# List rows of 129 floats without the base; the base stored to the output per group, routed rows added there by accumulating scatters

## What was changed

A list row holds 129 floats: the normalised token and its number. DVE adds the shared network's result to `res` in place for every group, and SP stores the base of each group to the output: 12 inside the loop over groups, 4 between the first loads of routed tiles. The output scatters carry `compute_op=ALU.add`, so they add to what the output holds. Rows of padding get rows of their own behind the tokens in a larger output (2944 rows of zeros, cut off after the kernel), in place of a number out of bounds. POOL makes the padding for all of them at group step 6, and SP stores it at step 8. DVE's output step of a tile is a copy in place of an addition. At the end one group is read back, and two stores follow.

```diff
-ROW = 2 * D + 1
+ROW = D + 1
-LATE = 4
+IN_LOOP = NG - 4
+SPARE_PAIRS = 2
+SPARES = 2 * SPARE_PAIRS + SINGLES
+PADS = E + SPARES
+DUMMIES = PADS * P
@@ SP
+            def store_base(g):
+                if g == NG - 1:
+                    sp.wait_ge(T.res_ready, NG)
+                else:
+                    sp.wait_ge(T.acc_ready, g + 1)
+                sp.dma_start(out_v[:, group(g), :], res[:, group(g), :]
+                             ).then_inc(T.base_stored if g < IN_LOOP else T.late_stored, 16)
...
+                if 0 <= i - 4 < IN_LOOP:
+                    store_base(i - 4)
+                if i == 8:
+                    sp.wait_ge(T.padding_ready, 2)
+                    sp.dma_start(out[TOK:TOK + DUMMIES, :].rearrange("(q p) d -> p q d", p=P), pads[:, :, 0:D]
+                                 ).then_inc(T.dummies_zero, 16)
+                    sp.dma_start(rows[LIST_ROWS:LIST_ROWS + SPARES * P, :].rearrange("(q p) c -> p q c", p=P),
+                                 pads[:, E:PADS, :]).then_inc(T.spares_padded, 16)
...
             for k in range(PERIOD - 1):
                 load_tile(tile(0, k), pairs_first[k])
+            store_base(NG - 1)
+            store_base(NG - 4)
+            store_base(NG - 3)
             sp.wait_ge(T.single_tables, 1)
             for k in range(PERIOD - 1, RING):
                 load_tile(tile(0, k))
+            store_base(NG - 2)
...
-            for k in range(LATE):
-                sp.dma_start(b4(y_late[k]), out_v[:, group(NG - 1 - k), :]).then_inc(y_read[k], 16)
+            sp.dma_start(b4(y_last), out_v[:, group(NG - 1), :]).then_inc(T.last_read, 16)
@@ POOL
+            def pad_rows():
+                nc.gpsimd.memset(padding[:, :], 0.0).then_inc(T.padding_ready, 1)
+                pool.wait_ge(T.padding_ready, 1)
+                nc.gpsimd.iota(pads[:, :, D].bitcast(I32), [[P, PADS]], base=TOK, channel_multiplier=1
+                               ).then_inc(T.padding_ready, 1)
...
             for i in range(2, NG):
-                if i >= 4:
-                    to_lists(i - 4)
+                to_lists(i - 2)
                 rstd2(i - 1)
-                if is_late(i - 2):
-                    to_lists(i - 2)
+                if i == 6:
+                    pad_rows()
...
-                            out_rows, bass.IndirectOffsetOnAxis(ap=row_in[t.slot][:, j, 2 * D:ROW].bitcast(I32), axis=0),
-                            row_out[t.slot][:, j * D:(j + 1) * D], None, bounds_check=TOK - 1, oob_is_err=False
-                        ).then_inc(scattered[t.slot], 16)
+                            out, bass.IndirectOffsetOnAxis(ap=row_in[t.slot][:, j, D:ROW].bitcast(I32), axis=0),
+                            row_out[t.slot][:, j * D:(j + 1) * D], None, bounds_check=TOK + DUMMIES - 1,
+                            oob_is_err=True, compute_op=ALU.add).then_inc(scattered[t.slot], 16)
+            pool.wait_ge(T.base_stored, IN_LOOP * 16)
+            pool.wait_ge(T.late_stored, (NG - IN_LOOP) * 16)
+            pool.wait_ge(T.dummies_zero, 16)
             run_routed(pool, slot)
@@ ACT
-            for k in range(1, LATE):
-                act.wait_ge(T.late_based, k)
-                act.dma_start(out_v[:, group(NG - 1 - k), :], b4(y_late[k])).then_inc(T.y_stored, 16)
@@ DVE
-                into = res[:, group(g), :] if is_late(g) else staged(g)[:, :, 0:D]
-                nc.vector.tensor_tensor(into, res[:, group(g), :], b4(bank[1][:, :]), ALU.add).then_inc(T.acc_ready, 1)
+                nc.vector.tensor_tensor(res[:, group(g), :], res[:, group(g), :], b4(bank[1][:, :]), ALU.add).then_inc(T.acc_ready, 1)
...
-                nc.vector.tensor_tensor(row_out[t.slot][:, j * D:(j + 1) * D], row_in[t.slot][:, j, 0:D],
-                                        bank[5 + j][:, 0:D], ALU.add).then_inc(T.r_out, 2 if is_single(t) else 1)
+                nc.vector.tensor_copy(row_out[t.slot][:, j * D:(j + 1) * D], bank[5 + j][:, 0:D]
+                                      ).then_inc(T.r_out, 2 if is_single(t) else 1)
...
-            add_base(0, T.last_based)
-            add_base(1, T.late_based)
-            dve.wait_ge(T.last_based, 1)
+            dve.wait_ge(T.last_read, 16)
             for j in range(G):
                 dve.wait_ge(T.last_down, j + 1)
                 at = slice(j * D, (j + 1) * D)
-                nc.vector.tensor_tensor(y_late[0][:, at], y_late[0][:, at], bank[LAST_BANKS[j]][:, 0:D], ALU.add
+                nc.vector.tensor_tensor(y_last[:, at], y_last[:, at], bank[LAST_BANKS[j]][:, 0:D], ALU.add
                                         ).then_inc(T.last_out, 1)
-            for k in range(2, LATE):
-                add_base(k, T.late_based)
```

More of the change, by code:

```diff
@@ L26 @@
 TILES = PAIRS + SINGLES
-ROW = 2 * D + 1
+ROW = D + 1
 PAD_TILES = TOK // R + 1
-LIST_TILES = E * PAD_TILES + 1
+LIST_ROWS = E * PAD_TILES * R
 RING = 8
@@ L42 @@
 LAST_BANKS = (1, 5, 6, 7)
-NOWHERE = 4 * TOK
+SPARE_PAIRS = 2
+SPARES = 2 * SPARE_PAIRS + SINGLES
+PADS = E + SPARES
+DUMMIES = PADS * P
 SIDE_PADS = 2
@@ L79, in halves @@
     return range(first, first + HALVES[i])
-def is_late(g):
-    return g >= NG - LATE
 def xattn_moe(nc, x, ctx_t, keys_in, values_in, w1s, w2s, w3s, W1, W2, W3, out):
     x_v = x.rearrange("b p d -> p b d")
-    out_v = out.rearrange("b p d -> p b d")
-    out_rows = out.rearrange("b p d -> (b p) d")
-    rows = nc.dram_tensor("token_rows", (LIST_TILES * R, ROW), F32).ap()
+    out_v = out[0:TOK, :].rearrange("(b p) d -> p b d", p=P)
+    rows = nc.dram_tensor("token_rows", (LIST_ROWS + SPARES * P, ROW), F32).ap()
     with ExitStack() as stack:
@@ L116, in xattn_moe @@
         numbers = sb("numbers", [P, B], I32)
-        padding = sb("padding", [P, ROW])
+        padding = sb("padding", [P, PADS * ROW])
         oh = [sb(f"oh{i}", [P, G, E], BF16) for i in range(2)]
@@ L205, in xattn_moe @@
                   for i in range(RING)]
-        y_late = [spent[:, k * G * D:(k + 1) * G * D] for k in range(LATE)]
+        y_last = spent[:, 0:G * D]
+        pads = padding[:, :].rearrange("p (q c) -> p q c", c=ROW)
         out_at = 2 * F + RING * 2 * ROW
@@ L227, in xattn_moe @@
         n2_ready n2T_ps hi_ready lo_ready gate_ps up_ps gelu_done inner_ready down_ps acc_ready
-        id_staged zero_acc lists_full pads_ready pair_rows pair_experts single_tables padded
+        id_staged lists_full pads_ready pair_rows pair_experts single_tables padded
         xT_ps x_hi x_ready s_turn_ps w12_copied w3_copied r_up_ps r_gelu r_inner r_down_ps r_out
-        last_based late_based last_down last_out y_stored
+        base_stored late_stored dummies_zero padding_ready spares_padded last_read last_down last_out y_stored
         act_passed dve_passed pool_passed""".split()
@@ L239, in xattn_moe @@
         scattered = [sem(f"scattered{i}") for i in range(RING)]
-        y_read = [sem(f"y_read{i}") for i in range(LATE)]
         def b4(ap, w=D):
@@ L283, in single_no, with rows_at, pad @@
             return SINGLES - 1 if t.slot % PERIOD != PERIOD - 1 else t.lap * (RING // PERIOD) + t.slot // PERIOD
[L285 to L290, removed]
+        def rows_at(table, engine, top):
+            return nc.values_load_multi_w_load_instructions(table, engines=[engine], min_val=0, max_val=top)[1]
+        def pad(queue, e, row):
+            queue.dma_start(rows[bass.ds(row, P), :], pads[:, e, :]).then_inc(T.padded, 16)
         first = RING + 2
@@ L346, in _ @@
                         load_half(n)
+                if 0 <= i - 4 < IN_LOOP:
[6 more added lines that the diff above has]
+                                 pads[:, E:PADS, :]).then_inc(T.spares_padded, 16)
             sp.dma_start(w3[:, 0:E * NK * D].rearrange("p (s d) -> p s d", d=D),
                          W3.rearrange("e (k p) d -> p (e k) d", p=P)).then_inc(T.w3_loaded, 16)
-            for j in range(2):
-                pad(sp, E * PAD_TILES * R + j * P)
             sp.wait_ge(T.pads_ready, 1)
-            for row in rows_at(pad_i[0:1, SIDE_PADS:E], mybir.EngineType.SP):
-                pad(sp, row)
+            for e, row in enumerate(rows_at(pad_i[0:1, SIDE_PADS:E], mybir.EngineType.SP, LIST_ROWS), start=SIDE_PADS):
+                pad(sp, e, row)
             def load_tile(t, row=None):
                 if row is None:
-                    row = sp.value_load(to[0:1, bass.ds(entry(t), 1)], min_val=0, max_val=(LIST_TILES - 1) * R)
+                    top = LIST_ROWS + (SPARES - (1 if is_single(t) else 2)) * P
+                    row = sp.value_load(to[0:1, bass.ds(entry(t), 1)], min_val=0, max_val=top)
                 if later_than(t, RING):
@@ L367, in _ @@
             sp.wait_ge(T.pair_rows, 1)
-            pairs_first = rows_at(to[0:1, 0:PERIOD - 1], mybir.EngineType.SP)
-            sp.wait_ge(T.padded, (E + 2) * 16)
+            pairs_first = rows_at(to[0:1, 0:PERIOD - 1], mybir.EngineType.SP, LIST_ROWS + (SPARES - 2) * P)
+            sp.wait_ge(T.spares_padded, 16)
```

(38 more changed lines are left out.)

## What the kernel has to compute

```python
x = x + cross_attention(ctx_1024, ctx_1024, layernorm(x))     # 64 x 128 x 128
h = layernorm(x).reshape(-1, 128)
geglu = lambda h, w1, w2, w3: gelu(h @ w1) * (h @ w2) @ w3    # 128 -> 512 -> 128
idx = argmax(h @ Wg, axis=-1)                                 # one of 8 experts per token
shared = geglu(h, w1s, w2s, w3s)
final = sum over e of where(idx == e, geglu(h, W1[e], W2[e], W3[e]), 0)
out = x + shared + final
```

## Where the time went without the edit

| | before |
|---|---|
| time, median of 3 runs | 451.61 us (451.17 to 452.58) |
| time of the profiled execution; its span | 451.88 us; 450.0 us |
| mean granted TensorE clock | 0.984 |
| busy share of the span | PE 93%, DVE 64%, ACT 59%, POOL 55% |
| PE busy in 80:100, 200:220, 220:240 us | 20.00, 18.46, 17.23 us |
| PE busy in 275:425 us (routed tiles) | 150.00 of 150 us |
| PE busy in 436:450 us (the end) | 6.62 of 14 us |
| DMA busy in 20:240, 240:255, 275:425, 436:450 us | 0.31, 0.60, 0.25, 0.54 |
| list scatters, POOL | 64, 1003 ns each, 2.9 us from issue to landing |
| output scatters, POOL | 71, about 0.97 us each, 2.5 us to landing (2.1 to 4.2) |
| loads of a pair of tiles (257 KB) | 2.8 us to landing |

### Profiler output for the unedited kernel

The page is one execution under the profiler, slowest core; times in us unless marked ns, Lnnn a source line. Parts: engine busy times, 40 slices in busy tenths (PEclk is TensorE's granted clock), DMA queues, the critical chain, the costliest instruction groups (busy, mean ns, idle before and its releaser), DMA issues. The chain is left out here.

```text
span 450.0 us, 10181 instructions
## 1 busy us (share of the span) xinstructions
PE 419.8 (93%) x3116; PEld 382.3 (85%) x3116; DVE 289.3 (64%) x819; ACT 263.6 (59%) x475; POOL 246.5 (55%) x388
## 2 busy tenths in 40 slices
PE   5778998999999999999889899999999999999993
PEld 4566887888888889787777899999999999999983
DVE  2666766678666676576567666757667666666553
ACT  2437564756566565656543376767666766767720
POOL 6786587667867787767674024433434433434330
PEclk9969999999999999999989999999999999999998
DMA  8122231334123422364125332223223223221006
GB/s 252 52 71 85 85 82 55 82 108 106 42 71 109 109 66 69 82 194 134 66 95 141 92 114 76 89 58 96 63 87 94 61 82 86 69 83 42 13 19 189
DMA packets 36012, 40.14 MB, mean 89 GB/s; under 512 B 4086, under 2 KB 29432, under 8 KB 35968
## 3 DMA queue, kind: packets, MB, share of 16 engines
q1 hardware_dynamic: 28464, 25.51, 21.5%
q0 software_dynamic: 5344, 12.63, 8.0%
q10 hardware_dynamic: 2160, 1.47, 1.1%
HBM read 24.60 MB, written 15.44 MB: 89 GB/s over the span
## 5 line engine op out<-in xcount | busy, mean ns | idle before, releaser
L535 POOL DMA_INDIRECT y<-row_buf,res x61 | 59.2, 971 | 89.8 <-DVE row_buf L924 81.2
L654 ACT CAST w_t<-w 128x1024 fp32r x82 | 85.3, 1044 | 9.1 <-issue 7.1
L494 POOL DMA_INDIRECT token_rows<-stage,pos x64 | 64.2, 1003 | 25.2 <-issue 22.7
L1275 PE MATMUL bank<-xh,w_t 128*128 128x256 f32 x240 | 72.3, 301 | 0.0
L662 ACT ACTIVATE sge<-bank 128x512 f32<-128x512 f32 x71 | 42.4, 597 | 50.7 <-PE bank L1277 48.6
L1277 PE MATMUL bank<-xh,w_t 128*128 128x256 f32 x240 | 67.5, 281 | 0.0
L1276 PE MATMUL bank<-xl,w_t 128*128 128x256 f32 x240 | 67.4, 281 | 0.0
L583 ACT ACTIVATE sge<-bank 128x512 f32<-128x512 f32 x64 | 38.4, 600 | 47.8 <-PE bank L1147 43.6
L809 DVE TENSOR_TENSOR sg<-sge,bank 128x512 f32<-128x512 f32 x64 | 43.8, 685 | 34.7 <-PE bank L1147 19.5
L1145 PE MATMUL bank<-parts_s,w 128*128 128x512 f32 x128 | 58.6, 458 | 5.5 <-ACT sge L583 3.6
L905 DVE TENSOR_TENSOR sg<-sge,bank 128x512 f32<-128x512 f32 x60 | 41.1, 686 | 34.2 <-ACT sge L662 34.1
(11 more groups left out here) (185 smaller groups left out, 853.7 us busy)
## 6 DMA issues: line engine op xcount, KB each, us to landing
res<-token_rows SPq DMA_DIRECT2D x30, 257.0 KB, 2.8
res<-x SPq DMA_DIRECT2D x16, 256.0 KB, 4.3
raw<-L_ffn_W SPq DMA_DIRECT2D x16, 256.0 KB, 3.7
cxT<-ctx_t SPq DMA_DIRECT2D x16, 154.0 KB, 3.0
res<-token_rows SPq DMA_DIRECT2D x11, 128.5 KB, 2.1
token_rows<-padding SPq DMA_DIRECT2D x8, 128.5 KB, 4.7
token_rows<-stage,pos POOLq DMA_INDIRECT x64, 2.9
res<-y SPq DMA_DIRECT2D x4, 256.0 KB, 3.8
```

The lines of the kernel that those rows point to most:

```text
L494: nc.gpsimd.indirect_dma_start(rows, bass.IndirectOffsetOnAxis(ap=pos[g % 4][:, j:j + 1], axis=0), stage[g % STAGES][:, j * ROW:(j + 1) * ...
L535: nc.gpsimd.indirect_dma_start(out_rows, bass.IndirectOffsetOnAxis(ap=row_in[t.slot][:, j, 2 * D:ROW].bitcast(I32), axis=0), row_out[t.slo ...
L654: nc.scalar.copy(w12_t[t.slot % 2][:, w * 2 * F:(w + 1) * 2 * F], w12[:, bass.ds(e * (4 * F) + w * 2 * F, 2 * F)].bitcast(F32)).then_inc(T ...
L1275: mm(dst, hi, xh[q][:, :], start=True, stop=False)
```

## A guess before measuring

The prediction took PE to bound both stages, busy for all of 275 to 425 us; its sum 451.6 - 3 - 1 - 1 + 0.5 gave about 447, forecast as 447.0 us with a range of 443.5 to 450.5.

## Measured

The edit cost 0.6% of the run time.

| | before | changed |
|---|---|---|
| time, median | 451.61 us (11 runs) | 453.97 us (453.12 to 455.18, 11 runs) |
| ratio to before, 95% interval | | 1.006 (1.0043 to 1.0077) |
| profiled execution; its span | 451.88; 450.0 us | 453.12; 451.3 us |
| PE's busy share; mean granted clock | 93%; 0.984 | 93%; 0.989 |
| PE busy in 30:60 us | 27.75 us | 24.69 us |

The kernel became slower by 0.6%, although its end is shorter. The end first: the chain of waits of the changed kernel, 425 to 452 us (start us, us, what), answers to the earlier trace rows.

The account below looks back on a forecast made before the run.

Parts of the forecast that it names:

- PE bounds both stages: First and routed stages: PE is the limit, so halved list rows, lighter tile loads and DVE's copy buy almost nothing there.
- The end 3 us shorter: End of the kernel: reading back one group saves 4 us, less 1 us allowed for the accumulating scatter, leaving 3 us.
- 1 us at the start of the routed stage: Start of the routed stage: shorter list scatters and lighter loads return about 1 us of PE's 1.5 us wait.
- 1 us from the late list writes: Last steps of the first stage: POOL loses its doubled list writes where PE is not fully busy, perhaps 1 us gained.
- 0.5 us for the padding: First stage: POOL's long padding fill and 2.5 MB of stores in SP's queue at step 8 cost 0.5 us.
- A slower scatter costs nothing inside the routed stage: Routed stage: a slower scatter costs nothing while it fits into the slack of a ring of eight slots.
- the way to a slower time that the prediction thought the strongest: Routed stage: accumulating scatters take several times 2.5 us, hold POOL and make PE wait, about 458 us; slower had chance 0.11.

## Looking back

### Why the prediction was wrong

The prediction was 447 us; the changed kernel took 453.97 against 451.61 us before, a ratio of 1.006 (1.0043 to 1.0077).

**The main cause is the order of POOL's work at steps 2 and 3 of the first stage.** That stage takes the tokens in 16 groups, and in each step of its loop POOL computes for one group and writes another to its list. List rows no longer need the shared network's result, so the loop writes group i - 2 to its list where it wrote group i - 4. At steps 4 to 13 this alters little, as each step had four list writes already. At steps 2 and 3 there were none. Now four of them, 5.1 us, stand in front of `rstd2`, the small reciprocal for which DVE's second layernorm and then PE's transpose wait. PE waited 6.9 us for that layernorm in 30 to 100 us where it had waited 2.1 us, and by group 4 its transposes came 5.5 us late. With the list writes alone put back to their old steps the kernel took 448.84 us; with them left at the new steps but behind `rstd2`, 448.82 us, since POOL had idle time there; and the kernel before, with POOL merely held for 4.6 us at these two steps, took 456.89 us. With the list writes out of the way, the rest of the change wins 2.9 us against the 451.71 us of the kernel before in the same measurement.

POOL takes its instructions in the order in which they are written: in the changed kernel the sums for `rstd2` were in `st` by 34.8 us, and POOL came to them at 40.34 us, 0.08 us after its last list write ended. The Trainium skill, "PSUM — Partial Sum Buffer", section "Engine vs sequencer instructions", says that GpSimd's queue is strictly first in, first out; the trace agrees, with this 0.08 us.

The points of the prediction:

- *"PE bounds both stages."* This is the step that failed. It held for the routed stage and for most of the first, but not for its early steps: in 30 to 60 us PE was busy for only 27.75 of 30 us even before the change, and at step 4, about 66 us, DVE waited 1.3 us for POOL's `rstd2`, with four list writes ahead of it, and PE 1.6 us for DVE. The prediction asked what the moved list writes take away from the late steps, and not what stands behind them at the early ones. Its sum has no term for that, and 5.5 us were lost there: 4.5 us by step 3, and 0.9 us at step 4. (With POOL held at steps 2 and 3 alone, step 4 added 1.1 us too.)
- *The end 3 us shorter.* It came to 4.1 us: from the issue of the last scatter to the end of the span 13.8 us before and 9.7 us after. The accumulating scatter took 3.18 us in the chain of waits where the plain one took 2.61, so 0.6 us more and not 1, and the read-back of one group took 3.19 us in place of 3.90 for four.
- *1 us at the start of the routed stage.* It came: PE no longer waits 1.5 us for the first tile, and the delay fell from 5.85 us at the last group of the first stage to 4.9 us at the first product of the routed tiles. It was 1.0 us as well in both kernels with the list writes moved.
- *1 us from the late list writes.* Nothing came from them. In 190 to 248 us of the kernel before, no wait of PE or DVE ends at POOL, and with the double list writes put back the transposes of the last two groups moved by only 0.1 us against each other. In the changed kernel the delay does fall by 0.95 us at the last group, but by luck with the clock: behind a wait of PE of 2.3 us the granted TensorE clock fell to 0.50 in the kernel before and stayed at 1.00 in the profiled execution of the changed one. Why it stayed is open.
- *0.5 us for the padding.* It was undersized. The delay grew by 0.84 us at the step where POOL fills the padding in 2.56 us: DVE's layernorm took 3.04 us beside the fill and 1.11 us before. With the list writes behind `rstd2` the fill came behind that layernorm, and this loss was gone. Another 0.42 us came at the step where 2.4 MB of padding are stored, where DVE waited 0.7 us for a load issued behind these stores; no run took the stores away.
- *A slower scatter costs nothing inside the routed stage.* Confirmed: accumulating scatters hold POOL for 1.55 us each in place of 0.97, and PE was busy for 139.89 of 140 us. With plain scatters the time was 454.68 us, no better. So the way to a slower time that the prediction thought the strongest, scatters that make PE wait in the routed stage, was not the one that came.

What the routed stage lost, 0.5 us between its first product and its last scatter, is not explained.

### What to carry to other kernels

When a change drops a dependence and so lets work start earlier, look up what stands right behind it in its engine's order at each step, the first steps above all: an engine that is busy for 55% on average can be the one that everything waits for over 30 us. The trace of the kernel before can show it: here, one wait of 1.3 us at the first step that had list writes ahead of `rstd2`. Put such work behind the small results that other engines wait for, in the gap where its engine would wait anyway. Here the move of one line is worth 5.2 us, more than the shortened end won.

### What the runs showed of the hardware

An indirect scatter of 128 rows of 512 bytes that adds holds POOL for 1.55 us against 0.97 us for one that overwrites, and lands 3.3 us after its issue against 2.5 us (medians of the kernels changed and before; 2.2 us in the kernel that differs from the changed one by plain scatters alone). The Trainium skill, "DMA: Bandwidth & Descriptors", section "SWDGE vs HWDGE vs iDMA", says that a DMA that accumulates has to be issued from GpSimd, whose software makes a pair of descriptors for each transfer; the trace shows POOL busy for each scatter, and longer for the adding ones.

List rows of half the size did not shorten the list writes on POOL: 1003 ns each, with rows of 257 and of 129 floats alike.

DVE can lose time to POOL without waiting for any of its results. A DVE instruction of the second layernorm (128x128, float32) took 0.34 us alone. Of the four in a row, the first two took 2.17 and 1.98 us beside POOL's fill of 128x2967 elements in the changed kernel and ended 0.1 to 0.2 us behind it, and two took 0.64 and 1.42 us beside POOL's conversion of weights at step 4 of the kernel before.

The granted TensorE clock can fall to 0.50 behind a wait of PE, and the same wait need not bring it down: behind the 2.3 us ahead of the transposes of group 14 it fell in four kernels of this case and stayed at 1.00 in two.
